# A two-layer gated cross-attention block on one core: normalisations on ScalarE, key side biases added by VectorE in PSUM, and new stage orders

**Profile.** One profiled execution on the slowest core, in us unless ns is written; L12 is line 12 of the kernel. 1 busy time (PEld: TensorE's weight loads), 2 busy tenths in 40 slices (PEclk: granted clock), 3 DMA queues, 4 the chain that ended last, 5 costly groups with the idle time before them and its releaser, 6 DMA issues.

```text
span 1812.8 us, 42025 instructions
## 1 busy us (share of the span) xinstructions
PE 1651.2 (91%) x13982; PEld 1461.1 (81%) x13983; DVE 1089.7 (60%) x2839; ACT 755.8 (42%) x1323; POOL 733.4 (40%) x1001
## 2 busy tenths in 40 slices
PE   5798999989899998989999898998839999999996
PEld 3687878778787877878787787877729999999996
DVE  2455666565666656566665656665586666666663
ACT  1332333333333333333333333333256777777674
POOL 3134333342433334243333424333244555455454
PEclk9999999989999998999999899999969999999999
DMA  3311101110110111011011101104064555555553
GB/s 118 76 29 30 39 18 39 27 45 18 42 39 17 39 27 45 17 43 39 17 39 27 45 15 44 39 17 128 18 184 74 87 87 84 84 87 84 84 87 47
DMA packets 173692, 96.45 MB, mean 53 GB/s; under 512 B 103008, under 2 KB 167392, under 8 KB 173664
## 3 DMA queue, kind: packets, MB, share of 16 engines
q1 hardware_dynamic: 147072, 60.62, 13.7%
q0 software_dynamic: 26592, 35.47, 11.8%
HBM read 44.51 MB, written 46.50 MB: 50 GB/s over the span
## 4 chain that ended last, share of the span: by engine, by line
PE 58%; issue 18%; POOL 13%; DVE 5%; ACT 3%; DMA 1%; SPq 0%; POOLq 0%; DVEq 0%; ACTq 0%
PE bank L1576 24%; PE scores L1576 11%; POOL sorted_rows L1109 4%; PE bank L1766 4%; PE scores L1766 3%; PE bank L1632 3%; PE scores L1723 3%; POOL rstd L1048 2%; POOL x L1057 2%; PE scores L1710 2%; PE bank L1816 2%; ACT routed L1224 1%; PE scores L1748 1%; DVE xn L1359 1%; PE scores L1691 1%
## 5 line engine op out<-in xcount | busy, mean ns | idle before, releaser
L1128 POOL DMA_INDIRECT out<-y,ids x142 | 222.9, 1569 | 235.3 <-ACT y L1260 155.3
L1186 ACT ACTIVATE turned_x<-bank 128x512 f32<-128x512 f32 x160 | 95.6, 597 | 371.3 <-PE bank L1632 371.3
L1387 DVE TENSOR_REDUCE mx<-scores 128x16 f32<-128x1232 f32 x128 | 183.6, 1434 | 74.5 <-PE scores L1691 66.5
L1576 PE MATMUL bank<-w,turned_x 128*128 128x256 f32 x768 | 201.4, 408 | 11.2 <-ACT turned_x L1186 10.4
L1547 DVE SCALAR_TENSOR_TENSOR h<-scores,relu 128x512 f32<-128x512 f32 x142 | 98.1, 691 | 163.2 <-ACT relu L1253 160.2
L1048 POOL TENSOR_TENSOR rstd<-var,half_power 128x2 f32<-128x2 f32 x96 | 67.8, 706 | 314.5 <-DVE var L1343 314.2
L1109 POOL DMA_INDIRECT sorted_rows<-routed,place x128 | 132.5, 1035 | 109.8 <-ACT routed L1224 43.7
L1576 PEld LDWEIGHTS bank<-w,turned_x 128*128 128x128 f32 x768 | 146.2, 200 | 35.1 <-ACT turned_x L1186 12.6
L1576 PE MATMUL scores<-xt_hi,own_hi 128*128 128x256 f32 x568 | 162.3, 286 | 7.2 <-DVE xt_lo L1534 7.2
L1576 PE MATMUL bank<-down_hi,ht_hi 128*128 x568 | 166.3, 293 | 1.0 <-ACT y L1260 1.0
L1576 PE MATMUL scores<-xt_hi,own_lo 128*128 128x256 f32 x568 | 162.0, 285 | 0.0
(11 more groups left out here) (215 smaller groups left out, 4094.6 us busy)
## 6 DMA issues: line engine op xcount, KB each, us to landing
xe<-sorted_rows SPq DMA_DIRECT2D x71, 257.0 KB
x_new<-x_rows SPq DMA_DIRECT2D x32, 256.0 KB, 2.7
out<-x_end SPq DMA_DIRECT2D x32, 256.0 KB
raw<-w_up_t SPq DMA_DIRECT2D x8, 512.0 KB, 6.3
raw<-w_down_t SPq DMA_DIRECT2D x8, 512.0 KB, 5.7
ctx<-ctx_t SPq DMA_DIRECT2D x32, 77.0 KB
vb<-v_rows SPq DMA_DIRECT2D x64, 38.5 KB
sorted_rows<-zero_rows SPq DMA_DIRECT2D x9, 257.0 KB, 5.7
```

Source lines behind the costliest of these rows:

```text
L1128: pool.indirect_dma_start(out=acc, out_offset=bass.IndirectOffsetOnAxis(ap=ids[j % RING][:, b:b + 1], axis=0), in_=y[j % RING][:, b], in_o ...
L1186: act.activation(turned_x[u][:].rearrange("p k t -> p (k t)"), bankA[:], ACT.Copy).then_inc(sem(f"t_ready{u}"), 1)
L1387: dve.tensor_reduce(mx[u][:, g, :, 0:2 * NC], sc[:, 0:NJ, 0:NC * PK].rearrange("p j (h s) -> p j h s", s=S), AX.X, ALU.max).then_inc(sem(f ...
L1576: last = pe.matmul(dst, w_, m, start=n == 0, stop=n == len(pairs) - 1)
```

**Starting point.**

| what | value |
|---|---|
| time, median of 3 runs (lowest to highest) | 1817.71 us (1813.73 to 1822.76) |
| profiled execution: span from first to last instruction | 1812.8 us (no time of its own is listed; the nearest timed run is 1813.73 us) |
| mean granted TensorE clock, share of full speed | 0.976 |
| TensorE matmul busy | 1651.2 us, 91% |
| VectorE busy | 1089.7 us, 60% |
| ScalarE busy | 755.8 us, 42% |
| GpSimd busy | 733.4 us, 40% |

**Task.**

```python
x = x + tanh(g_xattn[0]) * attention_0(layernorm(x), ctx)   # biases bq, bkv, bo; scores scaled by 1/sqrt(16)
x = x + tanh(g_ffn[0])   * (real(ifft(fft(layernorm(x)) @ w)) + bias)
x = x + tanh(g_xattn[1]) * attention_1(layernorm(x), ctx)   # softmax(q @ k + bias) @ v @ wo
x = x + tanh(g_ffn[1])   * moe(layernorm(x))                # 8 experts of 512, the best two of each token
# layernorm: (x - m) / sqrt(v + eps);  bias: one value by head and distance of key and query (buckets)
```

**Modification.** norm_start and norm go from VectorE to ScalarE: one activation of each 128-row half with scale rstd and bias -mean*rstd. For that, VectorE negates the mean in stats, and GpSimd multiplies it with rstd after the power. key_bias leaves TensorE; VectorE adds the float32 bias to the finished scores in PSUM, in two halves of two banks, and rest_bias adds that of the last keys. exp and exp_rest of the second layer wait for these additions. The bias tables are no longer split in a high and a low part and have a buffer of their own; the output of the last norm (xr) gets two buffers. All three stage lists are new.

```diff
@@ GpSimd
                     pool.wait_ge(sem(f"var_ready{u}"), num(t, 3, s))
                     pool.tensor_tensor(rstd[u][:], var[u][:], half_power[:], ALU.pow).then_inc(sem(f"rstd_ready{u}"), 1)
+                    pool.wait_ge(sem(f"rstd_ready{u}"), num(t, 6, 2 * s - 1))
+                    pool.tensor_tensor(shift_x[u][:], mv[u][:, :, 0], rstd[u][:], ALU.mult).then_inc(sem(f"rstd_ready{u}"), 1)
@@ ScalarE
+            def norm(t, s, u):
+
+                act.wait_ge(sem(f"rstd_ready{u}"), num(t, 6, 2 * s))
+                rows, to = (x_end[u], xr[u]) if s == 3 else (x[u], xn[u])
+                for c in range(NC):
+                    last = act.activation(to[:, c], rows[:, c], ACT.Identity, bias=shift_x[u][:, c:c + 1], scale=rstd[u][:, c:c + 1])
+                last.then_inc(sem(f"xn_ready{u}"), 1)
...
-                act.wait_ge(sem(f"sc_done{u}"), num(t, 2, l + 1))
+                if l == 0:
+                    act.wait_ge(sem(f"sc_done{u}"), num(t, 2, l + 1))
+                else:
+                    act.wait_ge(sem(f"biased{u}"), num(t, 2, n + 1))
@@ VectorE
+                dve.tensor_scalar(mean[:, :, 0], mean[:, :, 0], -1.0, None, ALU.mult)
...
-            def norm(t, s, u):
-                dve.wait_ge(sem(f"rstd_ready{u}"), num(t, 3, s))
-                if s == 3:
-                    wait(dve, f"routed_ready{1 - u}", num(t, 2, 2 * u))
-                rows, to = (x_end[u], xr) if s == 3 else (x[u], xn[u])
-                for c in range(NC):
-                    last = dve.tensor_scalar(to[:, c], rows[:, c], mv[u][:, c, 0:1], rstd[u][:, c:c + 1], ALU.subtract, ALU.mult)
-                last.then_inc(sem(f"xn_ready{u}"), 1)
...
+            def key_bias(t, u, n):
+
+                dve.wait_ge(sem(f"sc_done{u}"), num(t, 2, 2))
+                half = sc[:, 2 * n:2 * n + 2].rearrange("p j n -> p (j n)")
+                dve.tensor_tensor(half, half, bias_f[:, 2 * n:2 * n + 2].rearrange("p j g t -> p (j g t)"), ALU.add).then_inc(sem(f"biased{u}"), 1)
+
+            def rest_bias(t, u):
+
+                dve.wait_ge(sem(f"rest_done{u}"), num(t, 2, 2))
+                dve.tensor_tensor(sc[0:REST, 4], sc[0:REST, 4], rest_f[:].rearrange("p g t -> p (g t)"), ALU.add).then_inc(sem(f"rest_biased{u}"), 1)
@@ TensorE
-            def key_bias(t, u):
-
-                pe.wait_ge(sem("bias_lo_ready"), 2)
-                clear("scores")
-                for j in range(NJ):
-                    for b_ in (bias_hi, bias_lo):
-                        pe.matmul(sc[:, j], ident_r[:], b_[:, j].rearrange("p g t -> p (g t)"), start=b_ is bias_hi, stop=False)
-                hold("scores", f"pr_ready{u}", t, 4, 4)
...
-                if l == 1:
-                    for b_ in (rest_hi, rest_lo):
-                        pe.matmul(sc[0:REST, 4], ident_r[0:REST, 0:REST], b_[:].rearrange("p g t -> p (g t)"), start=b_ is rest_hi, stop=False)
```

More of the change, by code:

```diff
@@ L320, in first_pass @@
[L320 to L345, removed]
@@ L360, in first_pass @@
[L360 to L386, removed]
@@ L402, in first_pass @@
             run("load_x", n, 1)
-            run("values_out", n, 0)
[L404 to L477, removed]
@@ new lines, in first_pass @@
+            run("tables", n)
+            run("stats", n, 0, 0)
+            run("rstd", n, 0, 0)
+            run("norm_start", n, 0)
+            run("turn_start", n, 0)
+            run("turned_start", n, 0)
+            run("keys", n, 0)
+            run("keys_hi", n, 0)
+            run("keys_lo", n, 0)
+            run("queries", n, 0, 0)
+            run("queries_hi", n, 0, 0, 0)
+            run("queries_hi", n, 0, 0, 1)
+            run("stats", n, 0, 1)
+            run("keys", n, 1)
@@ new lines, in first_pass @@
+            run("spread", n, 0, 0)
+            run("queries_lo", n, 0, 0, 0)
+            run("keys_hi", n, 1)
+            run("queries_lo", n, 0, 0, 1)
+            run("spread_rest", n, 0, 0)
+            run("keys_lo", n, 1)
+            run("spread", n, 0, 1)
+            run("values", n, 0)
+            run("value_rows", n, 0)
+            run("by_query", n, 0, 0, 0)
+            run("bias_x", n, 0, 0)
+            run("values_out", n, 0)
+            run("spread_rest", n, 0, 1)
+            run("maxima", n, 0, 0, 0)
@@ L478, in one_pass @@
+            run("values", n, 1)
+            run("rstd", n, 0, 1)
             run("by_query", n, 0, 0, 1)
-            run("turn", t, "t3", 0)
-            run("sums", t, 1, 1, 1, 0)
-            run("sums", t, 1, 1, 1, 1)
-            run("gate", t, 0)
+            run("norm_start", n, 1)
+            run("turn_start", n, 1)
+            run("maxima", n, 0, 0, 1)
             run("turn_max", n, 0, 0)
-            run("turn", t, "a1", 1)
+            run("value_rows", n, 1)
+            run("max_turned", n, 0, 0)
@@ L493, in one_pass @@
             run("sums", n, 0, 0, 0, 0)
-            run("queries", n, 1, 0)
+            run("queries_hi", n, 1, 0, 1)
+            run("queries_lo", n, 1, 0, 0)
             run("sums", n, 0, 0, 0, 1)
             run("by_query", n, 1, 0, 0)
+            run("divide", n, 0, 0, 0)
+            run("queries_lo", n, 1, 0, 1)
+            run("bias", n)
             run("sums", n, 0, 0, 1, 0)
+            run("maxima", n, 1, 0, 0)
             run("sums", n, 0, 0, 1, 1)
-            run("turn", t, "t3", 1)
@@ new lines, in first_pass @@
+            run("turn", n, "a0", 0)
+            run("maxima", n, 1, 0, 1)
+            run("turned", n, "a0", 0)
+            run("rows_by", n, 0, 0)
+            run("add_x", n, 0, 0)
+            run("by_key", n, 1, 0)
+            run("turn_max", n, 1, 0)
+            run("max_turned", n, 1, 0)
+            run("stats", n, 1, 0)
+            run("less_max", n, 1, 0)
+            run("rstd", n, 1, 0)
+            run("by_key_rest", n, 1, 0)
+            run("norm", n, 1, 0)
+            run("bias_x", n, 0, 1)
@@ L514, in one_pass @@
+            run("exp_rest", n, 1, 0)
+            run("turn", n, "t1", 0)
+            run("turned", n, "t1", 0)
+            run("bias_x", n, 1, 0)
+            run("exp", n, 1, 0, 0)
             run("spread", n, 1, 0)
-            run("bias_x", n, 0, 1)
+            run("exp", n, 1, 0, 1)
+            run("rows_by", n, 1, 0)
+            run("add_x", n, 1, 0)
+            run("sums", n, 1, 0, 0, 0)
             run("spread", n, 1, 1)
-            run("spread_rest", n, 1, 1)
-            run("rstd", n, 1, 0)
@@ L527, in one_pass @@
-            run("gate", t, 1)
+            run("turned", n, "t2", 0)
+            run("divide", n, 1, 0, 1)
+            run("queries_hi", n, 0, 1, 0)
             run("rstd", n, 1, 1)
-            run("rows_by", n, 0, 0)
-            run("by_key", n, 1, 0)
-            run("stats", t, 3, 0)
-            run("value_rows", n, 0)
-            run("stats", n, 0, 1)
-            run("queries_lo", n, 0, 0, 0)
-            run("maxima", n, 0, 0, 0)
-            run("norm", t, 3, 0)
-            run("divide", t, 1, 1, 0)
@@ L552, in one_pass @@
-            run("stats", t, 3, 1)
-            run("norm", t, 3, 1)
-            run("by_key_rest", n, 1, 0)
-            run("turn", n, "t1", 0)
-            run("ranks", t, 1)
-            run("rows_by", n, 1, 0)
-            run("sums", n, 1, 0, 0, 0)
-            run("queries_lo", n, 1, 0, 0)
-            run("maxima", n, 1, 0, 0)
-            run("queries_lo", n, 1, 0, 1)
-            run("divide", n, 0, 0, 0)
-            run("divide", n, 0, 0, 1)
-            run("maxima", n, 1, 0, 1)
-            run("choose", t, 1)
@@ L629, in last_pass @@
             run("turn", t, "a0", 1)
+            run("turned", t, "a0", 1)
+            run("maxima", t, 0, 1, 0)
+            run("queries_hi", t, 0, 1, 1)
+            run("queries_lo", t, 0, 1, 0)
+            run("query_bias", t, 0, 1)
+            run("queries_lo", t, 0, 1, 1)
+            run("by_query", t, 0, 1, 1)
+            run("maxima", t, 0, 1, 1)
             run("rows_by", t, 0, 1)
-            run("query_bias", t, 0, 1)
-            run("by_query", t, 0, 1, 1)
-            run("key_bias", t, 0)
+            run("add_x", t, 0, 1)
@@ L634, in last_pass @@
             run("by_key", t, 0, 1)
             run("turn_max", t, 0, 1)
-            run("turn", t, "t1", 1)
-            run("less_max", t, 0, 1)
+            run("max_turned", t, 0, 1)
+            run("stats", t, 1, 1)
+            run("less_max", t, 0, 1)
+            run("by_key_rest", t, 0, 1)
+            run("norm", t, 1, 1)
+            run("key_bias", t, 0, 0)
+            run("turn", t, "t1", 1)
+            run("key_bias", t, 0, 1)
+            run("turned", t, "t1", 1)
+            run("rest_bias", t, 0)
@@ L638, in last_pass @@
+            run("exp", t, 0, 1, 0)
+            run("bias_x", t, 1, 1)
+            run("exp", t, 0, 1, 1)
             run("rows_by", t, 1, 1)
-            run("by_key_rest", t, 0, 1)
+            run("exp_rest", t, 0, 1)
+            run("add_x", t, 1, 1)
+            run("keys", n, 0)
```

(265 more changed lines are left out.)

367 lines of the change are left out of this document (115 added, 252 removed).

**After the run.** Faster: a run takes 1.4% less time than it did.

The changed kernel takes 1791.65 us (median of 4 runs, 1790.53 to 1793.01), the kernel before 1816.4 us (4 runs): a ratio of 0.9864, with a 95% interval of 0.9843 to 0.9886, or 24.8 us less. The profiled executions span 1812.8 and 1789.2 us.

A forecast was written before the change was run, and what follows sets the result against it. TensorE was taken to bound part 1: 74 us of bias matmuls leave it, less 18 us of new waits, so about 56 us of gain and 1762 us, with a range of 1736 to 1800 us.

The forecast's parts named there:

- what bounds the kernel and what leaves it: Part 1: TensorE sets the pace; the bias matmuls leaving it free 2.32 us a batch, 74 us over 32 batches.
- the price on the other engines: Part 1: VectorE's additions cost 3.0 us a batch, 96 us in all; ScalarE's normalisations about 120 us; both have room.
- 0.6 us of new waits on each batch, 18 us in all: TensorE in part 1: lost filler work, adjacent stages and exponentials waiting for VectorE take back 18 us of the 74 us.
- that the new order is a small matter: Part 1 stage lists: closer stages such as turn_max then less_max counted only within the 18 us of new waits.
- The strongest way to the other side: Norm path by GpSimd, ScalarE and VectorE costs TensorE 2.8 us a batch; about 1833 us; slower by over 0.5%: chance 0.08.

**Why the prediction was wrong.**

The forecast was 1762 us, 56 us faster; the kernel became 24.8 us faster, 1791.65 us. The direction was right and the size was not.

**Right: what bounds the kernel and what leaves it.** TensorE sets the pace in part 1, and the bias matmuls held it for 2.32 us a batch, 74 us in all. TensorE's busy time fell by 61.6 us. With the biases put back on TensorE, norms on ScalarE and the new order kept, the kernel took 1844.9 us, 53 us more, so this move is the source of the gain.

**Right: the price on the other engines.** VectorE's additions took 1.23 and 0.70 us where 1.2 and 0.6 us were estimated. The exponentials lost 2.0 us in all by waiting for VectorE. ScalarE's busy time rose by 124 us where 120 us were estimated, and that is in part luck: one activation took 0.59 us and not 0.47 us, but the two of a norm overlap (1.09 us for both).

**Wrong: the step "0.6 us of new waits on each batch, 18 us in all".** This term was mis-sized: TensorE's idle time rose by 38.0 us (161.6 to 199.6 us), nearly 1.2 us a batch. (By its own sum the term is 0.6 x 32 = 19.2 us.) Together with the smaller fall of its busy time, 61.6 - 38.0 = 23.6 us are left where 74 - 18 = 56 us were forecast. In passes at full clock the change was worth 1.4 us (78.3 to 76.9 us), for 4.6 us of matmuls taken out; some 11 us more came in passes with a stretch at the lower clock (mean granted clock from 400 to 1150 us 0.98 before, 1.00 after), which the prediction did not count on.

**The main cause of the measured outcome:** the bias matmuls left TensorE (53 us by the run that put them back), and TensorE now waits for normalised rows where it had worked. These waits rose from 0.4 to 3.2 us a pass. The path from a stage's matmuls through the addition to x, statistics, power, product and norm to the next transposes sets the time of several stretches of each pass. With the norm on ScalarE it took 4.35 us instead of 3.66 us from the addition to the end of the norm, in a stretch where bias matmuls of one batch had been. There the time from the matmuls whose result is added to x to the next such matmuls became 7.87 us (7.73 us before), although TensorE had over 2 us less to do.

That this path binds was shown by shortening and by lengthening it. Without the subtraction of the mean (no negation, no product, an activation of 501 instead of 593 ns) a pass at full clock took 74.7 us and the kernel 1744.8 us, 47 us less. With GpSimd's product made twice each wait grew by 0.26 us, the shortest pass took 78.2 us and the kernel 1841.5 us. Moving the score matmuls of by_key into the wait for the negated maxima changed nothing of the path: the transposes still began 6.54 us after the matmuls whose result is added to x (6.53 us).

**Wrong too: that the new order is a small matter.** The prediction saw that turn_max is followed at once by less_max and that the transposes "t1" have nothing between them and their rows_by, but put this and the other new waits together at 18 us. The new order with norms and biases on their old engines took 1853.3 us, 37 us more than the kernel before, and the waits it had named about doubled: from 400 to 1150 us those for negated maxima went from 4.3 to 8.5 us and those of the matmuls for transposed rows from 6.6 to 12.7 us. The waits for norms rose from 4.0 to 17.3 us with the norm still on VectorE, and stand at 29.5 us in the changed kernel. With the biases on VectorE as well they were 17.9 us. So about half of their rise comes without the longer norm.

In the new order the biases' move gains 41 us (norms on VectorE) or 53 us (norms on ScalarE), and the norms' move 8 us or 20 us. The longer norm is therefore no loss by itself. On VectorE it is shorter, but there it shares a queue with the additions, and sums and by_query wait behind it: the kernel took 1811.9 us, with 77.5 us for a pass at full clock against 76.9 us, and with more stretches at the lower clock.

**The strongest way to the other side** was named as the longer path by GpSimd, ScalarE and VectorE, at 2.8 us a batch. The path was the right one and the size was not: all waits together took 1.2 us a batch more of TensorE's time (38.0 / 32).

The Trainium skill, "ScalarE: Activation LUTs", section "Rules for kernel authors", advises VectorE for additions and products, for its speed in bf16, and budgets about 0.3 us an activation and 0.83 ns an element, which makes an estimate of 0.51 us for 256 elements. The trace, where all is float32, has 0.59 us with bias and scale and 0.50 us with scale alone, against 0.41 us on VectorE. So VectorE was the faster engine for the norm here too, but the kernel with the norms back on it was 20 us slower, and the measurement decides.

Open: which stages of the new order make the 37 us, how much of them is the place of the bias matmuls in that run (for one batch of each pair ahead of turn_max, where the kernel before had them behind it), and whether another order would hide the longer norm. The old order with the biases alone on VectorE was not tried.

**What to carry to other kernels.**

Work taken from the busiest engine pays only where that engine's queue, and not a chain through other engines, sets the time; measure the chain from a matmul's end to the next matmul that needs it, and compare it with the work between them. A single operation of 0.2 us on two columns, made a second time on a chain that ends in four waits of each loop pass, cost 50 us here, a good part of it by a lower clock. Price a change of stage order by itself: here it cost 37 us, where the two moves to other engines together brought 62 us.

**What the runs showed of the hardware.**

TensorE's clock fell to its lower level behind waits of less than 2 us. With the matmuls of by_key moved into the wait for negated maxima, one wait of 1.81 us and one of 0.69 us stood close together in each pass, and the eight matmuls after them ran at a granted clock of 0.51, the 1.2 GHz level, in 3.57 us instead of 1.99 us. At another place of the same pass waits of 1.81 and 0.65 us stood as close together, and the eight matmuls behind them took 1.99 us at a granted clock of 1.00; what makes the difference is open. With GpSimd's product for the norm made twice the mean clock from 400 to 1150 us fell from 1.00 to 0.97. The added waits so cost about three times their own length: 49.9 us, where four of 0.26 us a pass make about 17 us in 16 passes. The two levels that the trace shows, full and half, are those of the Trainium skill, "TensorE: Matmul & The Clock Gate", section "Part 1: The HAM clock gate": 2.4 and 1.2 GHz.

An activation (Identity) with a bias and a scale for each partition took 593 ns for 128x256 float32; one (Copy) with the scale alone, in the same place, took 501 ns.
